# Macaron block: normalization, logits, choice and gather taken half by half

**Profile.** One profiled execution on the slowest core, in us unless ns is written; L12 is line 12 of the kernel. 1 busy time (PEld: TensorE's weight loads), 2 busy tenths in 40 slices (PEclk: granted clock), 3 DMA queues, 4 the chain that ended last, 5 costly groups with the idle time before them and its releaser, 6 DMA issues.

```text
span 127.5 us, 3784 instructions; the slowest of 8 cores (122.5 to 127.5 us)
## 1 busy us (share of the span) xinstructions
PE 109.4 (86%) x1716; PEld 70.9 (56%) x1716; DVE 74.6 (59%) x152; ACT 32.2 (25%) x68; POOL 11.6 (9%) x25
## 2 busy tenths in 40 slices
PE   5969987709849989999999999998959969989891
PEld 5336555604516352469988887764427638656520
DVE  0370534203536299817999979674590563399991
ACT  1341044100011003370021555747022181111020
POOL 8061000000000000000033075000000000000000
PEclk9995589975785699999999999999999999999999
DMA  2879999999998869920000000000000000000013
GB/s 50 240 176 321 321 331 316 312 336 320 285 322 222 245 161 226 368 83 3 5 0 0 0 5 5 0 8 0 0 0 0 5 0 5 0 5 5 0 41 123
DMA packets 8467, 15.45 MB, mean 121 GB/s; under 512 B 386, under 2 KB 1796, under 8 KB 8452
## 3 DMA queue, kind: packets, MB, share of 16 engines
q1 hardware_dynamic: 7888, 14.55, 37.7%
q10 hardware_dynamic: 564, 0.67, 2.1%
HBM read 14.70 MB, written 0.52 MB: 119 GB/s over the span
## 4 chain that ended last, share of the span: by engine, by line
PE 70%; DVE 16%; issue 6%; DMA 4%; ACT 2%
PE PS L575 10%; PE PS L554 8%; PE PS L492 6%; PE PS L621 6%; DVE back L379 5%; PE PS L512 4%; PE PS L529 4%; DMA x<-in_x 4%; PE PS L681 4%; PE PS L651 4%; PE PS L696 3%; DVE pool_b L374 3%; PE PS L634 3%; PE PS L564 3%; DVE st L332 3%
## 5 line engine op out<-in xcount | busy, mean ns | idle before, releaser
L374 DVE STREAM_TRANSPOSE pool_b<-PS 128x512 f32<-128x512 f32 x16 | 15.6, 1049 | 9.6 <-PE PS L575 9.6
L492 PE MATMUL PS<-idle 128*128 128x512 bf16 x64 | 19.7, 429 | 0.0
L554 PE MATMUL PS<-w,pool_a 128*32 128x64 f32 x512 | 10.4, 238 | 5.6 <-issue 3.8
L575 PE MATMUL PS<-w,hT 64*32 64x256 f32 x256 | 12.7, 479 | 2.7 <-issue 2.2
L554 PEld LDWEIGHTS PS<-w,pool_a 128*32 128x32 f32 x512 | 9.3, 146 | 7.5 <-issue 4.7
L420 DVE TENSOR_REDUCE mw<-PS 128x4 f32<-128x512 f32 x16 | 10.1, 683 | 1.0 <-PE PS L651 0.9
L492 PEld LDWEIGHTS PS<-idle 128*128 128x128 bf16 x64 | 5.9, 107 | 8.6 <-issue 5.8
L286 ACT ACTIVATE pool_a<-PS 128x512 f32<-128x512 f32 x16 | 8.3, 604 | 7.4 <-PE PS L681 7.4
L264 ACT ACTIVATE hT<-PS 128x256 f32<-128x256 f32 x8 | 3.1, 387 | 27.7 <-PE PS L564 27.7
L367 DVE TENSOR_TENSOR back<-PS,b 128x256 f32<-128x256 f32 x8 | 3.4, 422 | 10.7 <-PE PS L554 10.7
L379 DVE STREAM_TRANSPOSE back<-pool_b 128x1024 f32<-128x1024 f32 x8 | 9.3, 1214 | 0.1
(11 more groups left out here) (74 smaller groups left out, 151.1 us busy)
## 6 DMA issues: line engine op xcount, KB each, us to landing
w<-in_w SPq DMA_DIRECT2D x8, 1024.0 KB, 16.5
wqkv<-in_wqkv SPq DMA_DIRECT2D x4, 768.0 KB, 7.5
wo<-in_wo SPq DMA_DIRECT2D x1, 1024.0 KB, 11.2
b<-in_b SPq DMA_DIRECT2D x1, 512.0 KB, 8.2
bv<-in_bv SPq DMA_DIRECT2D x1, 512.0 KB, 11.9
out<-x SPq DMA_DIRECT2D x4, 128.0 KB, 1.8
x<-in_x SPq DMA_DIRECT2D x1, 256.0 KB, 4.6
x<-in_x ACTq DMA_DIRECT2D x1, 256.0 KB, 4.1
```

What stands on the lines that cost most here:

```text
L374: dve.transpose(by_octet[:, g, o], PS[:, 2 * (g % 2) + o].rearrange("p (q d s) -> p q d s", q=QD, d=DB)).then_inc(s_blocks, 1)
L492: pe.matmul(PS[:, bank], idle[:, 0:P], idle[:], start=True, stop=True)
L554: op = pe.matmul(PS[k * 32:(k + 1) * 32, HID[g % 2], at:at + XF], PT[:, c, :, :, xs].rearrange("p x n -> p (x n)"), w1[:, g * OQ + m, c, k ...
L575: op = pe.matmul(PS[k * 32:(k + 1) * 32, 2 * (g % 2) + o, q * D:(q + 1) * D], hT[o * XF:(o + 1) * XF, g, q, k * 32:(k + 1) * 32], w2[o * X ...
```

**Timings so far.**

| | before |
|---|---|
| time, median of 3 runs | 130.9 us (129.15 to 131.01) |
| profiled execution: its own time | 129.31 us |
| profiled execution: span of the slowest core (core 7) | 127.5 us |
| spans of the eight cores | 122.5 to 127.5 us |
| busy: TensorE matmuls, VectorE, ScalarE, GpSimd | 86%, 59%, 25%, 9% of the span |
| chain that ended last: TensorE, VectorE, issue, DMA, ScalarE | 70%, 16%, 6%, 4%, 2% |
| products of `keep_warm` (line 492) | 64, 19.7 us busy |

**Reference program.**

```python
def ffn(x):                                   # grouped: 16 groups of 32 tokens per core
    logits = einsum('bntd,des->bntes', grouped, Wc) + bc + tie
    perm = (logits == max(logits, axis=-3)).astype(x.dtype)
    permuted = einsum('bntd,bntes->bnesd', grouped, perm)
    inner = relu(einsum('bnesd,esdf->bnesf', permuted, W1) + b1)
    result_permuted = einsum('bnesf,esdf->bnesd', inner, W2) + b2
    return einsum('bnesd,bntes->bntd', result_permuted, perm)

x = x + 0.5 * ffn(layernorm(x))
x = x + attention(layernorm(x))               # 4 branches by token % 4, 16 heads
x = x + 0.5 * ffn(layernorm(x))
```

**Modification.** The first half is normalized, turned and multiplied into its logits ahead of the second half's turn, on all engines. VectorE normalizes a half right behind its statistics, and in the second layer it takes the second half's statistics behind the first half's normalization. ScalarE takes a half's root right ahead of that half's `columns`. The number of filler products between the steps changes with it, and so does the PSUM bank of one of them.

```diff
--- before.py
+++ after.py
@@ -58,7 +58,7 @@
 BRANCH_WEIGHT = 1.0 / DIL
 
 
-WARM = {"stage": (9, 4, 10), "xn": (0, 5, 5), "xT": 2, "end": 2, "tokens": ((2, 2, 5), (2, 2, 2)), "choice": (2, 2), "chosen": 2}
+WARM = {"stage": (9, 4, 12), "xn": 5, "shift": 2, "xT": 2, "end": 2, "tokens": ((2, 2, 5), (2, 2, 2)), "choice": 1, "chosen": 2}
 
 
 FILL = 60
@@ -245,10 +245,8 @@
 
             def ffn(f):
                 ln = 2 * f
-                if f == 0:
-                    for h in range(HALVES):
-                        deviations(ln, h)
                 for h in range(HALVES):
+                    deviations(ln, h)
                     columns(ln, h)
                 act.wait_ge(s_choice_turned, HALVES * f + 1)
                 act.activation(choice[:, 0:TH].rearrange("p t (x o) -> p t x o", x=X2), PS[:, CH[0], 0:HT].rearrange("p (t o x) -> p t x o", t=TH, x=X2), ACT.Copy
@@ -314,8 +312,6 @@
             projected(2)
             act.activation(scratch[:], eps[:], ACT.Sqrt)
             projected(3)
-            deviations(2, 0)
-            deviations(2, 1)
             ffn(1)
 
         @block.vector
@@ -475,11 +470,16 @@
                 normalized(i)
             dve.wait_ge(s_spread, DIL)
             dve.wait_ge(s_xb, NT)
-            for h in range(HALVES):
+
+            def add(h):
                 for t in range(h * TH, (h + 1) * TH):
                     dve.tensor_tensor(x[:, t], PS[:, RES[t], 0:D], x[:, t], ALU.add).then_inc(s_added, 1)
-                statistics(2, h)
+
+            add(0)
+            statistics(2, 0)
+            add(1)
             normalize(2, 0)
+            statistics(2, 1)
             normalize(2, 1)
             ffn(1)
 
@@ -491,22 +491,19 @@
                 for _ in range(products):
                     pe.matmul(PS[:, bank], idle[:, 0:P], idle[:], start=True, stop=True)
 
-            def turn_xn(ln, bank):
-                for t in range(NT):
-                    if t == TH:
-                        keep_warm(bank, WARM["xn"][ln])
+            def turn_xn(ln, h):
+                for t in range(h * TH, (h + 1) * TH):
                     pe.wait_ge(s_xn, NT * ln + t + 1)
                     for c in range(C):
                         at = c * HT + t % TH * P
-                        op = pe.transpose(PS[:, t // TH, at:at + P], xn[:, t, c * P:(c + 1) * P], idf)
+                        op = pe.transpose(PS[:, h, at:at + P], xn[:, t, c * P:(c + 1) * P], idf)
                     op.then_inc(s_xn_turned, 1)
 
             def ffn(f):
-                turn_xn(2 * f, 3)
-                pe.wait_ge(s_shift, 16)
-                for h in range(HALVES):
+                def shifts(h):
                     pe.matmul(PS[:, LG[h], 0:HT], shift[:, 0:NX], shift[:, NX:NX + HT], start=True, stop=False)
-                for h in range(HALVES):
+
+                def logits(h):
                     pe.wait_ge(s_xT, HALVES * 2 * f + h + 1)
                     for c in range(C):
                         op = pe.matmul(PS[:, LG[h], 0:HT], wc[:, c], xT[:, c, h * HT:(h + 1) * HT],
@@ -531,11 +528,18 @@
                                                choice[g * GT:(g + 1) * GT, h * TH + t], start=True, stop=True)
                     op.then_inc(s_gat, 1)
 
-                keep_warm(3, WARM["choice"][0])
+                turn_xn(2 * f, 0)
+                pe.wait_ge(s_shift, 16)
+                shifts(0)
+                keep_warm(3, WARM["shift"])
+                logits(0)
+                turn_xn(2 * f, 1)
+                shifts(1)
                 turn_choice(0)
-                keep_warm(3, WARM["choice"][1])
+                logits(1)
                 gather(0)
                 turn_choice(1)
+                keep_warm(CH[0], WARM["choice"])
                 gather(1)
                 pe.wait_ge(s_PT_act, sum(ACT_GROUPS) * f + ACT_GROUPS[0])
                 keep_warm(0, WARM["chosen"])
@@ -723,7 +727,9 @@
             pe.wait_ge(s_first, 16)
             ffn(0)
             keep_warm(2, WARM["stage"][1])
-            turn_xn(1, 2)
+            turn_xn(1, 0)
+            keep_warm(2, WARM["xn"])
+            turn_xn(1, 1)
             keep_warm(7, WARM["xT"])
             pe.wait_ge(s_xT, HALVES * 2)
             queries_keys(0)
```

**Forecast.** The prediction took the first layer as bound by the load of weights, the second by a chain over VectorE, TensorE and ScalarE. Two second-layer terms of 0.8 us sum to 1.6 us; forecast 129.2 us, range 127.3 to 131.2 us.

**Effect.** Change in run time: -3.9%.

The change made the kernel faster: 125.07 us (median of 4 runs, 123.58 to 125.32) against 130.45 us of the kernel before beside it, a ratio of 0.9605 with a 95% interval of 0.9545 to 0.9664. The same pair was timed twice more, on other occasions: 126.45 against 130.23 us, and 126.04 against 129.56 us (0.9783, 0.9717 to 0.9849). So the gain is 3.5 to 5.4 us by the medians, where 1.7 us had been forecast; the first and the last ratio have intervals that do not overlap, so the same pair of kernels differed more between occasions than within one. Medians are of all runs, while the ratios and their intervals leave out the runs in the chip's slower state. The profiled execution took 123.58 us itself; its slowest core spans 121.8 us, the eight cores 118.9 to 121.8 us.

A forecast was written before the change was run, and what follows sets the result against it.

The forecast's parts named there:

- the second layer's head: Second feed-forward layer: a chain over VectorE, TensorE and ScalarE sets the pace; the sum of 1.6 us should reach the end.
- The first term: Second layer: the first half's normalization starts right after the second addition plus a short reciprocal, about 0.8 us earlier.
- the second: Second layer, turn to last gather: filler falls from nine products to three, 1.5 us less, of which 0.8 us counted.
- the first layer gives nothing: First layer: an earlier head only lengthens TensorE's 3.75 us wait, read as the load of the weights; nothing counted.
- The rival, a clock that falls in the second head: Second layer: less filler, low clock, logits 3.78 in place of 1.99 us, end near 133 us; slower by over 2%: 0.06.

**Why the time fell by more than was predicted.**

**The main cause is the second layer's head, and it was named rightly.** With the first half's normalization, turn and logits ahead of the second half's turn, the stretch from the first addition to the end of the last gather takes 11.09 us in place of 13.31 us, on every core of every profile that has the new order in that layer. Of the 3.5 to 5.4 us by which the two kernels differ, by the medians of three occasions, these 2.2 us are the largest part that the trace shows alike on every core. With the new order in the second layer alone the kernel took 126.19 and 126.84 us beside 129.37 and 129.56 us (ratios 0.980, 0.959 to 1.002, and 0.976, 0.969 to 0.982).

**The first term was right, the second too small.** The forecast was 129.2 us, 1.7 us under the 130.9 us then measured, and its two terms of 0.8 us each sum to 1.6 us. The prediction had the first turn of the second layer 0.8 us earlier, since VectorE takes the second half's statistics later: it is 0.86 us (2.84 in place of 3.70 us behind the first addition). It had the filler between the turn and the last gather fall by 1.5 us and counted 0.8 of it, on the ground that some filler covered waits: the stretch fell by 1.36 us (8.24 in place of 9.60 us). The likely reason is that the waits which the filler had covered went away with it, as TensorE now has the first half's logits to do while the second half is normalized; no run changed the filler without the order, so the two are not told apart.

**The step that failed is that the first layer gives nothing.** The prediction read an idle time of 3.75 us among the first expert products, from 24.78 us on, as the load of the weights, which would swallow any earlier head. That wait is not a load of weights. The chain calls it "issue", time in which the engine waited for nothing that the profile shows, and it lies inside a group of products that no semaphore divides. With 56 products fewer at the start of the program it moved 55 products further on, with seven more ahead of it seven products back, and it ends 1.5 us behind the landing of a packet of the DMA queue for instructions (27.02 and 28.53 us). So TensorE was waiting for instructions there, and such a wait moves with TensorE's own progress: on the slowest core it ended at 24.50 us after the change. To move it by the instruction count alone did not pay: with the 56 products fewer the kernel took 131.79 us beside 129.37 us, as TensorE then stopped 2.3 to 5.3 us at another place. Behind this wait the weights do set a bound: the second expert layer started at 29.2 us in the mean of the cores and starts at 27.1 to 27.4 us now, after a wait of 1.0 to 3.9 us for its weights on every core. So of the 4.2 us by which the head ends earlier 2.0 us are left there, and 1.3 us at the first token products (43.65 us as the mean of three profiles, against 44.92 us as the mean of three with the old order in that layer). The new order in the first layer alone took 0.990 (0.983 to 0.997) of the time before, about 1.3 us. On top of the second layer's gain it is not told apart from nothing: the whole change took 126.04 us beside 126.84 us for the second layer alone, but by the ratios 0.978 and 0.976 of the time before.

**Why that head got shorter was not seen at all.** Nothing in the sum spoke of the second half of `x`. It lands up to 2.2 us after VectorE is done with the statistics of the first half; the old order had the first half wait for it, TensorE idled up to 2.8 us before its first turn, and on at least six of eight cores the granted clock then fell to 0.5 within the head. With the old order of VectorE and ScalarE put back in that layer the head ended 2.7 us later, at 18.0 us, and the kernel took 126.94 us beside 126.04 us, with intervals that overlap. Filler that kept the clock up on seven of eight cores in the old order ended the head 2.1 us earlier than before, and no gain in the time was seen (130.22 beside 130.23 us, few runs). So most of a shorter first head is lost before the end.

**The rival, a clock that falls in the second head, did not come about**: the stretch is 11.08 to 11.10 us on all cores, with a third of the filler.

**What stays open.** The two shares sum to 3.5 us (2.2 and 1.3), near the medians of two of the three comparisons (3.5 and 3.8 us; the ratio of the first of these says 2.0 to 3.7 us); the remaining one showed 5.4 us. In its profiles the latest core begins the first layer's token products 3.7 us earlier than before (43.78 in place of 47.44 us), which with the 2.2 us of the second layer is about what the span of the slowest core fell by (127.5 to 121.8 us). So the surplus arose in the first layer, and it goes with the clock there: in that run one core has it fall between 32 and 42 us, against six and four in the other two, whose latest cores begin the token products at 46.9 and 46.0 us. Over these three profiles it is 16.8 to 19.3 us from the start of the second expert layer to the first token product on cores with that fall, and 14.8 to 15.4 us on those without. Why so few cores fell in that run was not tried, so the surplus over the two shares is chance as far as the runs show.

**What to carry to other kernels.**

Where halves of the input land apart, let no engine's program order put the second half's first step ahead of the first half's second step; the wait that this saves is not in any sum of busy times (here the first head ended 4.2 us earlier). Filler that covers waits is part of the path as soon as the order leaves no waits to cover: here 1.36 of its 1.5 us came off, where half had been counted. Ahead of calling a wait a load, see whether a semaphore stands at that place; a break inside a group without one moves with the instruction count, and what an earlier arrival is worth is read at the next bound behind it.

**What the runs showed of the hardware.**

The profile has a DMA queue named instruction, and counts its packets as a share of the same 16 DMA engines as the loads. The page's row of that queue, kernel after:

```profile
q8 instruction: 13, 0.21, 0.7%
```

That is some 16 KB a packet. It brings TensorE's instructions: the breaks inside its groups of products move with the number of products ahead of them and end 1.0 to 1.6 us behind the landing of a packet. In the kernels before and after and in the one with more filler, two such breaks lie 126 products apart, each with a load of its operand into TensorE. While the DMA engines are busy with weights (a share of 0.98 to 1.04 between 12 and 32 us on the slowest core after), such a break costs 2.2 us on that core, 2.3 to 4.4 us in the kernel before, and up to 5.3 us with 56 products fewer ahead. In the second layer, with no loads, the kernel after has no break of this kind in its expert products, and the one with 56 products fewer has breaks of up to 0.8 us. The Trainium skill ("Runtime: NRT & Kernel Launch", section "Instruction fetch mechanics") says that an engine's instructions are refilled in 16 KiB blocks of 256 over the sequencer's own DMA queue, and that the cost is mostly hidden. The size agrees with the packets here, and 126 products with a load each are 252 instructions; that it is hidden does not hold during this kernel's weight loads, and the measurement decides.
